# The causal mask of the last attention: two matmuls per pair of heads on TensorE, or a select on GpSimd

**Profile.** How to read it: one execution, slowest core, us unless ns; L and a number is a source line. 1 busy time by engine, 2 the same in 40 slices (tenths; PEclk the granted TensorE clock), 3 DMA queues, 4 the chain that set the end, 5 groups by cost and what they waited for, 6 DMA issues and landing times. The chain is left out here.

```text
span 10295.1 us, 120965 instructions
## 1 busy us (share of the span) xinstructions
PE 7796.2 (76%) x43454; PEld 3744.6 (36%) x43454; DVE 6842.1 (66%) x12758; ACT 4591.7 (45%) x7390; POOL 2836.7 (28%) x1523
## 2 busy tenths in 40 slices
PE   5777778697777967777786977779677777869674
PEld 2352335323353233523353233532335233532353
DVE  5767586675866768675866758667676758667213
ACT  3533554344543645335543445436353355435321
POOL 4600073101810046000731018100460007310242
PEclk9987899778997989878997889879898789978897
DMA  2010000100001000100001000100001000010025
GB/s 86 1 47 1 13 17 1 47 1 20 10 18 30 1 29 1 47 1 13 17 1 47 1 16 10 28 20 1 23 1 47 1 11 10 1 47 1 26 59 179
DMA packets 144444, 239.50 MB, mean 23 GB/s; under 512 B 38339, under 2 KB 109806, under 8 KB 137296
## 3 DMA queue, kind: packets, MB, share of 16 engines
q1 hardware_dynamic: 108752, 198.01, 6.7%
q0 software_dynamic: 16512, 24.07, 0.8%
q10 hardware_dynamic: 18560, 9.44, 0.3%
HBM read 135.42 MB, written 122.68 MB: 25 GB/s over the span
## 5 line engine op out<-in xcount | busy, mean ns | idle before, releaser
L1712 DVE TENSOR_REDUCE l_attention_mx<-bank 128x1 f32<-128x512 f32 (+3 forms) x2880 | 1765.3, 659 | 654.2 <-PE bank L1566 348.1
L1664 ACT ACTIVATE l_attention_pr<-bank 128x1024 f32<-128x1024 f32 (+3 forms) x1856 | 1414.6, 798 | 1090.8 <-PE bank L1588 614.4
L715 POOL TENSOR_TENSOR l_scan_hc<-l_scan_state,l_scan_cbc 128x960 f32<-128x960 f32 (+1 forms) x640 | 1356.3, 2135 | 140.5 <-DVE l_scan_state L692 133.3
L1566 PE MATMUL bank<-l_attention_K,l_attention_Q 48*128 48x512 f16 (+3 forms) x3200 | 1109.3, 414 | 67.3 <-DVE l_attention_mx L1712 52.0
L623 PE MATMUL bank<-l_scan_hc,cf 128*128 128x480 f32 (+1 forms) x2560 | 1137.6, 564 | 16.5 <-POOL l_scan_hc L715 16.5
L692 DVE TENSOR_TENSOR_SCAN l_scan_state<-bank,l_scan_end,l_scan_u 128x480 f32<-128x480 f32 (+1 forms) x1024 | 1122.2, 1154 | 7.1 <-ACT bank L660 7.1
L1584 PE MATMUL bank<-l_attention_Q,l_attention_K 51*128 51x512 f16 (+3 forms) x3712 | 825.7, 354 | 50.1 <-DMA l_attention_Q<-l_attention_rows 35.7
L1599 PE MATMUL bank<-l_attention_pr,l_attention_V 128*32 128x512 f32 (+3 forms) x7424 | 855.9, 537 | 0.0
L490 POOL MEMSET gpad<- 128x2500 f32 x8 | 17.4, 2181 | 3011.8 <-issue 2965.7
L639 ACT ACTIVATE l_scan_cbc<-bank 128x480 f32<-128x480 f32 (+1 forms) x640 | 354.8, 554 | 816.1 <-POOL l_scan_hc L715 622.6
L953 PEld LDWEIGHTS bank<-l_attention_V,l_attention_pr 128*128 128x128 f32 x5184 | 691.1, 194 | 54.6 <-ACT l_attention_pr L991 3.2
(11 more groups left out here) (349 smaller groups left out, 12775.3 us busy)
## 6 DMA issues: line engine op xcount, KB each, us to landing
dram_parts<-l_attention_hl SPq DMA_DIRECT2D x64, 576.0 KB, 10.5
l_attention_Q<-dram_parts SPq DMA_DIRECT2D x48, 576.0 KB, 7.2
l_attention_K<-dram_parts SPq DMA_DIRECT2D x48, 576.0 KB, 7.8
dram_y<-dram_zero SPq DMA_DIRECT2D x16, 1152.0 KB, 8.2
l_combine_y<-dram_y SPq DMA_DIRECT2D x8, 2304.0 KB, 18.4
dram_buf<-A SPq DMA_DIRECT2D x10, 1188.0 KB, 14.0
l_expert_xe<-dram_buf SPq DMA_DIRECT2D x48, 247.5 KB, 3.1
X<-in_x SPq DMA_DIRECT2D x16, 576.0 KB, 8.4
```

Of the source, the lines that this page charges most:

```text
L715: nc.gpsimd.tensor_tensor(hc[:, s % LAG, :, 0:w], state[:, s % LONG, :, 0:w], mid(cbc[:, s % RING, 0:w], NH2), ALU.mult).then_inc(z.hc_rdy, 1)
L1566: ins = nc.tensor.matmul(bank[:, b, a * n * P:(a + 1) * n * P], Q[at:at + ROWS, r, j * P:(j + 1) * P], K[at:at + ROWS, r, m0 * P:(m0 + n) ...
L1664: nc.scalar.activation(pr[:, at:at + 2, c0:c0 + w], bank[:, 2 * (e % 2):2 * (e % 2) + 2, c0:c0 + w], ACT.Exp).then_inc(z.p_rdy, 1)
L1712: nc.vector.tensor_reduce(mx[:, units[u][0], h0:h0 + 2 * nh - 1:2, j, m0 // GN], bank[:, first_bank((what, x)), 0:nh * n * P].rearrange("p ...
```

**Timings so far.**

| what | value |
|---|---|
| median of 3 runs | 10292.16 us (10283.22 to 10301.57) |
| the profiled execution | 10296.93 us, its span 10295.1 us |
| granted TensorE clock, mean of the span | 0.861 |
| TensorE busy over the span | 7796.2 us (76%) |
| VectorE busy | 6842.1 us (66%) |
| ScalarE busy | 4591.7 us (45%) |
| GpSimd busy | 2836.7 us (28%) |
| mask matmuls of the transposed scores (L1588) | 1152, median 229 ns each |
| exps (L1664) | 1856, 1414.6 us busy; 614.4 us of idle time before them ended by L1588 |
| maxima (L1712) | 2880, 1765.3 us busy |

**Computes.**

```python
q = split_heads(x @ wq.T + bq)
k = split_heads(x @ wk.T + bk)
v = split_heads(x @ wv.T + bv)
scores = jnp.einsum('bhqd,bhkd->bhqk', q, k) * scale
mask = jnp.triu(jnp.ones((T, T), dtype=bool), k=1)
scores = jnp.where(mask[None, None], jnp.float32(-1000000000.0), scores)
attn = jax.nn.softmax(scores, axis=-1)
out = jnp.einsum('bhqk,bhkd->bhqd', attn, v)
```

**Patch.** The two mask matmuls of a pair of heads go. After the exps of such a pair GpSimd sets those with key after query to zero in place, with one select by position over two heads x 128 columns, 72 selects per image. The values of such a step wait for its two selects too. The masks on the pieces stay as they are.

```diff
--- before.py
+++ after.py
@@ -1409,7 +1409,7 @@
     ROWS = 3 * K3
     with ExitStack() as ctx, stage(
             nc, "link ve lnv rstd a_rdy tr_ps tr_sb qk_ps h_rdy l_rdy pick_ps q_rdy k_rdy v_ps v_rdy v_pad v_one s_ps mx "
-                "parts rt_ps rt_sb rows st_ps p_rdy pv o_sb d_ps den rden on_rdy o_ps x_rdy x_out") as (block, z):
+                "parts rt_ps rt_sb rows st_ps p_rdy cut pv o_sb d_ps den rden on_rdy o_ps x_rdy x_out") as (block, z):
         t = tiles(nc, ctx, "l3_attention_")
         st, mv, tmp, rstd = t("st", [P, NT, 6]), t("mv", [P, NT, 2]), t("tmp", [P, NT]), t("rstd", [P, NT])
         AT, aT = t("AT", [P, NT, C]), t("aT", [P, T])
@@ -1498,6 +1498,10 @@
             c0 = max(mt - j0, 0) * P
             return c0, n * P - c0
 
+        def on_diagonal(s):
+            u, mt = steps[s]
+            return mt >= GROUPS[units[u][1]][0]
+
         def span(u):
             j0, n = GROUPS[units[u][1]]
             return j0 * P, n * P
@@ -1578,14 +1582,10 @@
                 e = 2 * s + hp
                 if e >= 2:
                     pe.wait_ge(z.p_rdy, e - 1)
-                diag = mt >= j0
                 for a in range(2):
                     at = PAIR_ROWS * a
                     ins = nc.tensor.matmul(bank[:, 2 * (e % 2) + a, c0:c0 + w], K[at:at + ROWS + 3, g * NP + hp, mt * P:(mt + 1) * P],
-                                           Q[at:at + ROWS + 3, g * NP + hp, j0 * P + c0:j0 * P + c0 + w], start=True, stop=not diag)
-                if diag:
-                    for a in range(2):
-                        ins = nc.tensor.matmul(bank[:, 2 * (e % 2) + a, c0:c0 + P], k.cstb("ident"), k.cstb("maskT"), start=False, stop=True)
+                                           Q[at:at + ROWS + 3, g * NP + hp, j0 * P + c0:j0 * P + c0 + w], start=True, stop=True)
                 ins.then_inc(z.st_ps, 1)
 
             def values(s):
@@ -1593,6 +1593,8 @@
                 g, i = units[u]
                 c0, w = columns(s)
                 pe.wait_ge(z.p_rdy, 2 * (s + 1))
+                if on_diagonal(s):
+                    pe.wait_ge(z.cut, 2 * sum(on_diagonal(q) for q in range(s + 1)))
                 if mt == 0 and u:
                     pe.wait_ge(z.o_sb, u)
                 for h in range(GL):
@@ -1677,6 +1679,15 @@
             nc.gpsimd.memset(V[:, :, :, K3:K3 + 1], 1.0).then_inc(z.v_one, 1)
             pool.wait_ge(z.a_rdy, NI)
             nc.gpsimd.tensor_tensor(k.X[:], k.X[:], mid(k.b_o3[:], NT), ALU.add).then_inc(z.x_rdy, 1)
+            for s in range(NS):
+                if on_diagonal(s):
+                    c0 = columns(s)[0]
+                    for hp in range(2):
+                        at = 2 * (2 * s + hp) % RING
+                        p = pr[:, at:at + 2, c0:c0 + P]
+                        pool.wait_ge(z.p_rdy, 2 * s + hp + 1)
+                        nc.gpsimd.affine_select(p, p, pattern=[[0, 2], [1, P]], compare_op=ALU.is_ge, fill=0.0, base=0,
+                                                channel_multiplier=-1).then_inc(z.cut, 1)
 
         @block.vector
         def _(dve):
```

**Predicted.** TensorE's in-order stream was taken to set the pace in the last attention. From 10292 us, 105 us gained and 8 us of exposed selects added gave 10195 us, between 10125 and 10275.

**After the run.** New time over old: 0.985, so faster.

The changed kernel takes 10145.41 us (median of 4 runs, 10135.3 to 10147.81), the kernel before, with one more run beside it, 10296.86 us (4 runs). The ratio is 0.985, with a 95% interval from 0.9832 to 0.9867: 151 us less, 1.5%.

A forecast was written before the change was run, and what follows sets the result against it.

The forecast's parts named there:

- 0.22 us at full clock: TensorE's stream in the last attention: time one pair of mask matmuls holds it, for 52 pairs per image.
- 0.43 us at the 1.2 GHz level: TensorE's stream around the loop's start: a mask pair put at twice its price at nearly full clock.
- some 20 of an image's 72 pairs: Start of each image's attention loop: mask pairs taken to run at granted clock 0.50.
- the 160 forecast: TensorE's stream: 20 us of mask matmuls removed per image, 160 us over eight.
- only two thirds come back: Attention loop: where VectorE's maxima run without a gap, TensorE only waits; 105 us of 160 gained.
- Its busy share of 70%: VectorE's maxima in the first image's loop: 70% of the window, the ground for discounting the saving.
- An estimate of 0.6 to 1.1 us each: GpSimd's new selects of 256 columns, two in a step, estimated from its elementwise operations.
- That they hide: Selects between exps and values: 5.6 us until the values read, so hidden except at an image's end.
- The 1 us charged for the end of each image: Selects behind an image's last exps: some 1 us exposed each time, 8 us in all.
- a clock longer at its lower level: TensorE pauses more for VectorE, clock 0.50 some 40 us longer per image: about 10355 us; slower 0.10.

The follow-up runs named there:

- the zeros on half the rows: Changed kernel plus two zero matmuls per diagonal pair behind its scores, each on 51 array rows with 64 weight columns: 10268.15 us, 0.9952 of before.

**Why the prediction was right in direction and too small in size.**

**Main cause.** The time that came back is mostly that of the two mask matmuls in TensorE's in-order stream, at the place where they stood, behind the scores. With two matmuls of zeros put back there, and neither masks in the scores nor exps waiting for them, the kernel took 10298.64 us, 0.9992 of the kernel before beside it (interval 0.998 to 1.0005): of the 1.5% gained, at most 0.2% was left. Besides, TensorE spent 99 us less at its lower clock level, by an estimate worth 31 us.

**What a pair costs.** The forecast took 0.22 us at full clock, and that is what the pairs show. It took 0.43 us at the 1.2 GHz level, where the timeline shows 0.33 (908.13 to 908.46), and put some 20 of an image's 72 pairs there, where the trace of the kernel before has 10 to 17, 101 of all 576. This makes 475 x 0.22 + 101 x 0.33 = 138 us over eight images, instead of the 160 forecast.

**The step that failed: only two thirds come back, because VectorE limits part of the stretch.** The forecast cut 160 us to 105 for this; 151 came back, 126 of them at the same clock. Loops with 105.8 us at 1.2 GHz took 348.3 to 348.8 us before and 332.9 us after, 15.7 us less, which is 126 us over eight images: nine tenths of the price, not two thirds. VectorE does limit the loop: with each maximum reading half its keys, the kernel before fell from 10298.96 to 10016.36 us. But that takes little from this change. With VectorE so lightened in both kernels, loops with the same 61.4 us at 1.2 GHz took 316.4 and 299.6 us, 134 us over eight images, hardly more than the 126 with full maxima. TensorE's idle time in front of the pieces that ended with a maximum grew by 6 us only (52.0 to 58.3), and VectorE's idle time ahead of the maxima fell from 654.2 to 522.0 us when the masks went: much of the time that TensorE spent on masks VectorE spent waiting for its next piece. Its busy share of 70% had been read as a limit that holds at the masks too; an engine can limit one stretch of a loop and wait in the next.

**The selects.** An estimate of 0.6 to 1.1 us each, drawn from two-input operations, was too high: 0.41 us. That they hide was right: without them the kernel took 10138.34 us against 10145.41, no difference beyond the spread. The 1 us charged for the end of each image, 8 us in all, does not show either: loops with 88.7 us at 1.2 GHz took 328.2 us with the selects and without.

**What the forecast left out: a gain by the clock.** It named a clock longer at its lower level as the way to a slower end. The clock went the other way. Summed over the eight loops, as length x 2 x (1 - granted clock), the time at 1.2 GHz is 874 us before and 775 us after; over the whole span the clock was 0.857 to 0.865 in seven runs of the kernel before and 0.865 to 0.866 in the four of the changed one. Within a kernel, a loop with one us more at 1.2 GHz took 0.31 us longer (a straight line through the loops of all eight kernels traced). The 99 us are then an estimated 31 us, and 126 and 31 make 157, against the 154 us measured in the loops. Of the 283 us that half maxima gave the kernel before, an estimated 127 are the clock's in the same way (874 to 464 us). This is a fit and no experiment, and why the clock rose was not shown.

So that the time came out inside the forecast range is in part luck: the pairs were priced too high and the cut for VectorE was too deep, which work against each other, and the clock's gain had no term.

**What stays open.** With the same zeros put four in a row ahead of the values, and the selects kept, the kernel took 10177.14 us, only 32 us more than without them. Their price is lower there, 0.33 us for four, but 0.33 x 36 steps x 8 images is still 95 us. Part of the missing 63 us is the clock: the profiled execution of that run (10154.94 us, its fastest) had 649 us at 1.2 GHz in its loops against 775, by the 0.31 an estimated 39 us. Loops with 88.7 us at 1.2 GHz took 336.1 to 336.3 us with these zeros and 328.2 us without, 64 us over eight images. The other 31 of the 95 us may be time in which TensorE waited anyway; that is not shown. Nor is it shown what makes a pair behind the scores dearer than half of the four. And TensorE's weight loads of the pieces, which run ahead of its matmuls, waited 807.0 us for maxima, against 722.7 before; how much of that lay behind running matmuls was not separated.

**What to carry to other kernels.**

Price an instruction of an in-order stream from start to start at its place, at both clock levels, and look at what the consumer does just there: if it idles, most of the price can come back, as here, whatever its mean busy share. Before discounting a saving for a second engine that is busy, make that engine lighter in both kernels and compare the distance, between stretches that spent the same time at the lower clock level. A mask by position on an idle engine was free here, where the pipeline already left 4.1 us between the select and its reader.

**What the runs showed that was not expected.**

- Small matmuls cost by their place: the same pair took 0.22 us between scores and pieces, and half of a four in a row, 0.17 us, ahead of the values; and the kernel lost 153 us with the first, 32 us with the second.
- TensorE's clock moved with such changes. In the loops of the eight images the time at 1.2 GHz was 887 us with the zeros behind the scores, 649 us with as many zeros ahead of the values, and 464 to 467 us with half maxima, in one execution each. Single executions spread: with the zeros on half the rows it was 990 us, in the slowest of six. Over the whole span the four runs with zeros ahead of the values had a clock of 0.869 to 0.873, the four without them 0.865 to 0.866.
- A select by position over 256 columns took 409 ns on GpSimd, where its two-input operations took 1813 ns for 768 columns and 2217 ns for 960: 2.1 ns for each further column, an estimate of 540 ns for 256 before any fixed part.
